# Seven borders in turn between the wide and the narrow products of a three-layer graph network

## The edit

Each of the fourteen steps now picks one of seven borders by its number modulo seven: the wait of before ("hold"), a product on a constant tile of ones of 128, 64 or 256 columns with no wait, a wait for the end of `dense1` placed behind the first tile of `support3` ("last done"), the last tile of `dense1` in halves of 256 columns with no wait ("narrow end"), and nothing ("none"). The border in the end part of the kernel keeps its wait.

```diff
@@ -410,7 +410,7 @@
                         pe.wait_ge(x_lo_ready, 1)
                     aggregate_tile(0, 0, k)
 
-            def dense1(r, u):
+            def dense1(r, u, narrow_end=False):
 
                 c = graph(r, u)
                 for h in range(FT):
@@ -418,18 +418,26 @@
                     for k in range(FT):
                         if h == 0:
                             pe.wait_ge(ax_lo_ready, 2 * c + k + 1)
-                        mm = three_passes(acc_c[h][:], w_hi[:, 0, k, cols], w_lo[:, 0, k, cols],
-                                          axT_hi[:, k], axT_lo[:, k], k == 0, k == FT - 1,
-                                          h1_near_end if h == k == FT - 1 else None)
+                        if narrow_end and h == k == FT - 1:
+                            for mine in (slice(0, F), slice(F, N)):
+                                mm = three_passes(acc_c[h][:, mine], w_hi[:, 0, k, cols], w_lo[:, 0, k, cols],
+                                                  axT_hi[:, k, mine], axT_lo[:, k, mine], False, mine.stop == N,
+                                                  h1_near_end if mine.stop == N else None)
+                        else:
+                            mm = three_passes(acc_c[h][:], w_hi[:, 0, k, cols], w_lo[:, 0, k, cols],
+                                              axT_hi[:, k], axT_lo[:, k], k == 0, k == FT - 1,
+                                              h1_near_end if h == k == FT - 1 else None)
                     mm.then_inc(h1_done, 1)
 
             BY_K = [(m, k) for k in range(FT) for m in range(MT)]
             BY_BANK = [(h * PER_BANK + m, k) for h in range(HALVES) for k in range(FT) for m in range(PER_BANK)]
 
-            def support(acc, hT_hi, hT_lo, layer, lo_ready, done, c, order):
+            def support(acc, hT_hi, hT_lo, layer, lo_ready, done, c, order, hold_at=None):
 
                 for i, (m, k) in enumerate(order):
                     half, at, cols = m // PER_BANK, m % PER_BANK * F, slice(m * P, (m + 1) * P)
+                    if i == hold_at:
+                        pe.wait_ge(h1_done, FT * (c + 2))
                     if m == 0:
                         pe.wait_ge(lo_ready, 2 * c + k + 1)
                     first = all(n // PER_BANK != half for n, _ in order[:i])
@@ -443,10 +451,14 @@
 
                 support(acc_b, h1T_hi, h1T_lo, 1, h1_lo_ready, s2_done, graph(r, u), BY_K)
 
-            def support3(r, u, order):
+            def spacer(width):
+
+                nc.tensor.matmul(acc_a[0][:, :width], ones[:, :P], ones[:, :width], start=True, stop=True)
+
+            def support3(r, u, order, hold_at=None):
 
                 pe.wait_ge(w_lo_ready, 2)
-                support(acc_a, h2T_hi, h2T_lo, 2, h2_lo_ready, s3_done, graph(r, u), order)
+                support(acc_a, h2T_hi, h2T_lo, 2, h2_lo_ready, s3_done, graph(r, u), order, hold_at)
 
             def hidden2(r, u):
                 s, b = u % SLOTS, graph(r, u)
@@ -493,13 +505,19 @@
                         if ks[-1] == MT - 1:
                             mm.then_inc(y_done, 1)
 
+            BORDERS = ["hold", 128, 64, "last done", "narrow end", 256, "none"]
+
             def step(r, u):
                 aggregate(r, u + 1)
                 hidden2(r, u)
-                dense1(r, u + 1)
-
-                pe.wait_ge(h1_near_end, graph(r, u + 1) + 1)
-                support3(r, u, BY_K)
+                border = BORDERS[u % len(BORDERS)]
+                dense1(r, u + 1, border == "narrow end")
+
+                if border == "hold":
+                    pe.wait_ge(h1_near_end, graph(r, u + 1) + 1)
+                if isinstance(border, int):
+                    spacer(border)
+                support3(r, u, BY_K, 1 if border == "last done" else None)
                 support2(r, u + 1)
                 output(r, u, HALF_PARTS)
```

## The program it belongs to

```python
def _gcn_layer(x, adj, W, b):
    support = jnp.einsum('bnf,fh->bnh', x, W)
    return jnp.einsum('bnm,bmh->bnh', adj, support) + b

h = jax.nn.relu(_gcn_layer(x, adj, W1, b1))
h = jax.nn.relu(_gcn_layer(h, adj, W2, b2))
out = _gcn_layer(h, adj, W3, b3)
x = _layernorm(x + out, axis=-1)      # eps 1e-5
```

## The kernel as it stood

| what | value |
|---|---|
| time, median of 3 runs | 411.3 us (411.27 to 411.31) |
| the profiled execution's own time | 411.03 us |
| span of its trace | 409.2 us |
| TensorE products busy | 402.8 us (98%) |
| TensorE weight loads busy | 358.5 us (88%) |
| VectorE busy | 311.0 us (76%) |
| ScalarE busy | 181.3 us (44%) |
| mean granted TensorE clock | 0.999 |

### Profiler output for the unedited kernel

One profiled execution on the slowest core, in us unless ns is written; L12 is line 12 of the kernel. 1 busy time (PEld: TensorE's weight loads), 2 busy tenths in 40 slices (PEclk: granted clock), 3 DMA queues, 4 the chain that ended last, 5 costly groups with the idle time before them and its releaser, 6 DMA issues.

```text
span 409.2 us, 6891 instructions
## 1 busy us (share of the span) xinstructions
PE 402.8 (98%) x2538; PEld 358.5 (88%) x2538; DVE 311.0 (76%) x646; ACT 181.3 (44%) x301; POOL 105.7 (26%) x81
## 2 busy tenths in 40 slices
PE   8999999999999999999999999999999999999995
PEld 5889889898898989989898898989989898898994
DVE  3665978869687795978869787795978869787545
ACT  3646263461726426163461725427163361724334
POOL 3422303323122232303323122232302323126012
PEclk9999999999999999999999999999999999999999
DMA  8993071361805418053360805418062260201003
GB/s 255 205 178 56 26 151 30 104 102 38 168 2 135 72 51 155 26 131 50 97 110 29 177 2 130 76 51 155 26 136 46 91 116 26 77 2 52 2 2 104
DMA packets 137352, 35.24 MB, mean 86 GB/s; under 512 B 117104, under 2 KB 136816, under 8 KB 137328
## 3 DMA queue, kind: packets, MB, share of 16 engines
q1 hardware_dynamic: 137040, 34.61, 38.8%
q10 hardware_dynamic: 288, 0.26, 0.2%
HBM read 26.48 MB, written 8.39 MB: 85 GB/s over the span
## 4 chain that ended last, share of the span: by engine, by line
PE 97%; DVE 1%; DMA 1%; issue 0%; POOL 0%; POOLq 0%; ACT 0%; DVEq 0%
PE acc_b L345 11%; PE acc_b L349 11%; PE acc_b L346 11%; PE acc_c L345 10%; PE acc_c L346 10%; PE acc_c L349 10%; PE acc_a L345 6%; PE acc_a L381 5%; PE acc_a L382 5%; PE acc_a L385 5%; PE acc_a L346 5%; PE acc_a L349 5%; DMA adj_raw<-in_adj 1%; PE turned L371 0%; DVE stats L736 0%; DVE y L732 0%
## 5 line engine op out<-in xcount | busy, mean ns | idle before, releaser
L276 POOL TENSOR_TENSOR x_lo<-x_rows,x_hi 128x1024 fp32r<-128x1024 f32 x15 | 36.2, 2411 | 149.4 <-DVE x_hi L692 149.4
L345 PE MATMUL acc_c<-s_hi,adjT_hi 128*128 128x256 f32 x248 | 68.6, 277 | 0.0
L346 PE MATMUL acc_c<-s_lo,adjT_hi 128*128 128x256 f32 x248 | 68.5, 276 | 0.0
L349 PE MATMUL acc_c<-s_hi,adjT_lo 128*128 128x256 f32 x248 | 68.5, 276 | 0.0
L552 ACT ACTIVATE axT_hi<-acc_a 128x512 fp32r<-128x512 f32 x32 | 19.1, 598 | 105.8 <-PE acc_a L349 104.5
L545 ACT ACTIVATE adjT_hi<-turned 128x512 fp32r<-128x512 f32 x62 | 36.7, 600 | 52.9 <-DVE turned L648 49.7
L291 POOL TENSOR_TENSOR rstd<-var_eps,minus_half 128x2 f32<-128x2 f32 x30 | 22.5, 750 | 133.5 <-DVE var_eps L720 133.5
L750 DVE TENSOR_SCALAR y<-y,mean,rstd 128x256 f32<-128x256 f32 x56 | 50.5, 943 | 4.7 <-POOL rstd L291 4.7
L346 PE MATMUL acc_b<-adjT_lo,s_hi 128*128 128x512 f32 x128 | 49.8, 389 | 0.0
L345 PE MATMUL acc_b<-adjT_hi,s_hi 128*128 128x512 f32 x128 | 49.8, 389 | 0.0
L349 PE MATMUL acc_b<-adjT_hi,s_lo 128*128 128x512 f32 x128 | 49.8, 389 | 0.0
(11 more groups left out here) (99 smaller groups left out, 977.4 us busy)
## 6 DMA issues: line engine op xcount, KB each, us to landing
adj_raw<-in_adj SPq DMA_DIRECT2D x60, 256.0 KB, 4.5
out_y<-y SPq DMA_DIRECT2D x31, 256.0 KB, 2.2
x_rows<-in_x SPq DMA_DIRECT2D x15, 512.0 KB, 3.5
adj_raw<-in_adj SPq DMA_DIRECT2D x1, 1024.0 KB, 8.0
w_raw<-in_W SPq DMA_DIRECT2D x3, 256.0 KB, 8.3
b_rows<-in_b SPq DMA_DIRECT2D x1, 512.0 KB, 10.2
x_rows<-in_x SPq DMA_DIRECT2D x3, 128.0 KB, 4.3
x_rows<-in_x ACTq DMA_DIRECT2D x1, 128.0 KB, 2.8
```

The costliest lines, as they stand in the source:

```text
L276: nc.gpsimd.tensor_tensor(x_lo[:], x_rows[s][:], x_hi[:].bitcast(F32), ALU.subtract).then_inc(x_lo_ready, 1)
L345: nc.tensor.matmul(acc, st_hi, mv_hi, start=start, stop=False)
L346: mm = nc.tensor.matmul(acc, st_hi, mv_lo, start=False, stop=False)
L349: return nc.tensor.matmul(acc, st_lo, mv_hi, start=False, stop=stop)
```

## Measured

The edit cost 0.93% of the run time.

The changed kernel takes 414.93 us (414.8 to 415.3) where the one before takes 411.31 us beside it: a ratio of 1.0093, 95% interval 1.0081 to 1.0105, 3.6 us more. The traced span grew from 409.2 to 413.0 us.

A forecast was written before the change was run, and what follows sets the result against it. TensorE, with 97% of the chain, was taken to bound the kernel. 411.3 us plus 1.4 us for borders without a wait and 0.2 us for spacers gave 412.9 us, with a range of 411.0 to 415.4 us.

The forecast's parts named there:

- TensorE sets the end: Whole kernel: TensorE carries 97% of the chain that ended last, so every nanosecond its products lose or gain reaches the end.
- The price of the wait: At the border from wide to narrow products: the second narrow product starts 0.22 us after the first, costing about 0.11 us.
- The long step without a wait: Behind a border without a wait, seen near the kernel's end: narrow products step by 0.118 us, 0.0045 us more each.
- The shorter life: Narrow products behind a border: the slower step heals after about 25 of them, so nothing is gained or lost.
- The count of narrow products: Behind a border: 48 products of the two feature products and 96 of the output.
- too large worst case: Slower step through the whole narrow run behind a border: it costs 0.65 us, 0.54 us more than the wait.
- 0.35 us for a border without a wait: At "none" and "narrow end", where nothing empties the pipeline: +0.35 us for each of four visits, 1.4 us together.
- The spacers: Borders of 128, 64 and 256 columns: at most a narrow step added, 0.11 us dropped; +0.03 us for each of six visits.
- The prediction's own bad case: At the spacer borders: if the spacers do not line the pipeline up again, they pay up to 0.6 us.
- The late wait: At "last done", behind three narrow products: it should cost what the early wait does.
- The sum: Whole kernel: 411.3 us plus 1.4 us and 0.2 us gives 412.9 us.

## Looking back

### Why the prediction was right in its outcome and wrong in its count and two of its terms

**The main cause of the outcome.** At ten of the fourteen borders (all but the kept wait and the 64-column product on ones) TensorE came out of the wide products with a longer step: the 256-column products behind them start every 0.1178 us instead of every 0.1133 us, for all 96 of the narrow stretch. That is 0.43 us for each such stretch, 0.11 us of which comes back where the wait's gap is gone. A kernel with nothing at all fourteen borders isolates it: every narrow stretch steps by 0.1178 us, a step takes 24.95 us instead of 24.61 us, and the kernel 4.7 us more (415.67 against 411.0 us; 14 x 0.34 = 4.8 us).

**TensorE sets the end, so what its products lose reaches it.** Right. The chain is 97% TensorE before and after, and what its steps lost came out in the span but for the spread of the kernel's head: twice the sum of the six changed steps is 4.0 us, the span grew by 3.8 us (its head was 0.3 us shorter), the median time by 3.6 us.

**The price of the wait, 0.11 us.** Right, and read from starts, not durations: the second narrow product starts 0.22 us instead of 0.11 us after the first, once at every visit.

**The long step without a wait, 0.118 us.** Right in size; it was seen before the change at one border near the end. How long it lasts was left open between 25 products and the whole narrow stretch. In the fourteen steps it is the whole, at all eighteen visits of a bare border (four in two executions of the changed kernel, fourteen with nothing everywhere). The shorter life was a real possibility all the same. In the kernel before, near its end, the feature products behind those 24 slow ones go back to the short step within three products, with no gap: first, fourth and last of them, where the last slow one began at 395.03.

```profile
395.15 0.28 PE L345 MATMUL acc_a<-w_hi,h2T_hi 128*128 128x256 f32 x1
...
395.50 0.28 PE L345 MATMUL acc_a<-w_hi,h2T_hi 128*128 128x256 f32 x1
...
397.77 0.28 PE L349 MATMUL acc_a<-w_hi,h2T_lo 128*128 128x256 f32 x1
```

That is (397.77 - 395.50) / 20 = 0.1135 us, and the changed kernel does the same there. So the long step can also end without a wait, and why it does so there and at no step before is not known. The average on the page hides all of this: the output's products only went from 277 to 280 ns.

**The count of narrow products.** Wrong. The prediction took 48 feature products and 96 of the output, 144 in all; the output has 4 tiles of 4 blocks of 3 passes, 48, and a stretch is 96. The price of a long step to the end is therefore not 0.54 us but 0.32 us (96 times 0.0045 us, less the wait's 0.11 us). Measured, the stretch with no wait is 0.33 us longer (11.54 against 11.21 us) and its whole step 0.34 us. The forecast took 0.35 us for a border without a wait, about two thirds of its too large worst case and with no sum behind it; that it met the 0.34 us is luck.

**The spacers, +0.03 us each, 0.2 us in all.** This term, for the single products on ones, failed most. They measured +0.45 us (128 columns), +0.05 us (64) and +0.47 us (256), 1.9 us for the six visits. The prediction's own bad case, that they do not line the pipeline up and pay up to 0.6 us, is what came at four of the six. A spacer is not nearly free either, and a narrower one is not cheaper: with spacers of 16 to 112 columns at all fourteen borders every stretch had the long step and took 11.66 us against 11.54 us with nothing, and those of 128 and 256 columns took the same, so with the long step behind it a spacer costs 0.12 to 0.13 us.

**The late wait, as good as the early one.** Wrong: the wait behind three narrow products was to cost nothing more than the one of before, and measured +0.32 us a visit, 0.65 us in all. It stands on the fourth narrow load and is over (at 108.28 us, where that load begins at 108.35 us as it does without a wait), so it holds nothing. A wait on an even earlier product of the wide tile, placed ahead of the narrow stretch and also over on arrival, measured the same 11.54 us as nothing; one on the very last wide product, which really holds, brought the short step but paid 0.22 us more than the wait of before (11.43 against 11.21 us).

**The sum.** 1.4 + 0.2 + 0 = 1.6 us was forecast, 1.4 + 1.9 + 0.65 = 4.0 us is what the steps show (bare and halved borders, spacers, late wait). The spacers are 1.7 us of the difference of 2.4 us between these sums and the late wait is the rest. The time came at 414.9 us instead of 412.9 us, inside the range but near its top.

**What selects the step** is not settled. What is shown:

- Behind a border of a step it lasts to the end of the stretch, in all three kinds of narrow product (0.1177, 0.1177 and 0.1178 us behind the border with nothing), while the transfers beside them ran at 109, 168 and 0 GB/s; so it does not follow that traffic.
- A gap alone does not bring the short step. A wait placed between the two feature products makes the same gap each time, and it turned the long step into the short (0.1134 us after) and the short into the long (0.1179 us after), at two visits each.
- Loading 96 columns of weights instead of 128 in the output exchanged the two steps behind six of seven borders rather than removing them, with no gap. At 224 and 240 moved columns there is one step of 0.1116 us.
- The unchanged code repeats its own outcome (the spacer of 64 columns short, those of 128 and 256 long, in two traced executions). But near the head of every kernel the 24 products of the second layer stand behind a gap, and with nothing of the code ahead of them changed their step was 0.113 us in the kernel before ((20.36 - 17.98) / 21) and 0.118 us in the one with nothing at all borders ((20.55 - 18.08) / 21).

All this would fit two streams, the moving columns and the next weights, that hold one of two offsets against each other, so that a few ns decide between them. The traces show no such offset: in short and in long stretches alike each weight load starts within 0.01 us of the product ahead of it. No run set an offset, so this stays an argument and is not shown.

The Trainium skill, "TensorE: Matmul & The Clock Gate", section "Back-to-back issue gap", says that in a stream of loads and products the spacing is set by both. The runs here fit that: 224 and 240 moved columns step alike at 0.1116 us, so there something other than the moved columns sets the step. The same section's formula for the gap of products taken alone at the full clock gives, as an estimate, 109 ns for 256 columns and 216 ns for 512; the traces here have 113.3 and 227 ns at best, and these decide.

### What to carry to other kernels

When TensorE is the whole chain, measure the distance between product starts on both sides of a border, not the durations or the busy share: 4.5 ns a product, invisible on a page that says 98% busy, was 1% of this kernel. Here a wait whose semaphore comes from the last wide product but one was worth its 0.11 us ahead of 96 narrow products (11.21 against 11.54 us). It must really hold, so look for the gap in the timeline. A second one among the narrow products cost 0.53 us behind the first (11.74 us). Measure such a product or wait again after other code changes, since the 64- and the 256-column spacer exchanged their outcomes when only the output was edited. Count the products behind a border from the loops before pricing it.

### What the runs showed of the hardware that was not expected

- 256-column fp32r products with a weight load each have two lasting steps, 0.1133 and 0.1178 us, at a full clock of 2.4 GHz; 288-column ones stepped by 0.132 us behind all seven borders, 224- and 240-column ones by 0.1116 us.
- One product on constants between wide and narrow ones costs 0.12 to 0.13 us where the long step stands behind it (11.66 against 11.54 us), the same at 16 as at 256 columns.
- A wait inside a narrow stretch can change its rate for all that follows, in either direction (0.1177 to 0.1134 us, 0.1132 to 0.1179 us), and the rate can also change with no gap at all (0.118 to 0.1135 us in 24 products near the end of the kernel before).
